# Three engines' programs for the turns of cold blocks: loops over turns written out in line

### Which function is being tuned?

```python
def _L0_gnn_ref(x, edge_val, W, b, edge_row, edge_col):
    support = x @ W + b
    deg = jax.ops.segment_sum(vals, cols, num_segments=n)   # with self edges
    xs = support * (deg ** -0.5)[:, None]
    msgs = xs[cols] * vals[:, None]
    agg = jax.ops.segment_sum(msgs, rows, num_segments=n)
    return agg * (deg ** -0.5)[:, None]

x = x + _L0_gnn_ref(_layernorm(x), edge_weight, W, b, src, dst)
x = x + _L0_ffn_ref(_layernorm(x)[None], ...)[0]
```

### Which lines change?

VectorE's, ScalarE's and TensorE's programs call a new function that runs all 32 turns in line, with the turn's number known when the program is built. TensorE's second program, for inputs whose hot edges don't fit (`gathered`, not taken with these inputs), keeps its loops, and so do SyncE and GpSimd.

```diff
+        def turns_in_line(turn):
+            for i in range(NI):
+                turn(i, i)
+
         def turns(eng, turn):
 
             for i in range(R0 + 1):
...
             act.wait_ge(s_degall, 1)
             act.wait_ge(s_cleared, 16 * ZCH * K)
-            turns(act, act_turn)
+            turns_in_line(act_turn)
             sums_out(NBC - 1, S4 - 1)
...
-            turns(dve, dve_turn)
+            turns_in_line(dve_turn)
...
             def pe_messages(gathered):
-                turns(pe, lambda i, like: pe_turn(i, like, gathered))
+                if gathered:
+                    turns(pe, lambda i, like: pe_turn(i, like, gathered))
+                else:
+                    turns_in_line(lambda i, like: pe_turn(i, like, gathered))
                 mix(NBC - 1, 1)
```

### What does the profiler show before the change?

How to read it: one execution, slowest core, us unless ns; L and a number is a source line. 1 busy time by engine, 2 the same in 40 slices (tenths; PEclk the granted TensorE clock), 3 DMA queues, 4 the chain that set the end, 5 groups by cost and what they waited for, 6 DMA issues and landing times.

```text
span 1656.1 us, 32622 instructions
## 1 busy us (share of the span) xinstructions
PE 1441.9 (87%) x8179; PEld 1168.6 (71%) x8179; DVE 1382.6 (83%) x4971; ACT 632.2 (38%) x1631; POOL 1066.0 (64%) x842
## 2 busy tenths in 40 slices
PE   5999967688998888999999899899945959999996
PEld 4777745455556666888878788788832429999996
DVE  5888878999999999998988989889724967777876
ACT  6777542221222222333333233332311655554443
POOL 6111138887777888888778777777882213666776
PEclk9999969989999998999999999999967979999998
DMA  9930067776566667777666666666669930000000
GB/s 299 411 124 0 1 187 90 91 108 81 76 82 87 89 90 100 97 100 100 94 89 93 89 91 91 92 89 93 93 74 249 334 114 1 26 25 25 25 25 29
DMA packets 156405, 167.86 MB, mean 101 GB/s; under 512 B 15477, under 2 KB 150306, under 8 KB 156296
## 3 DMA queue, kind: packets, MB, share of 16 engines
q0 software_dynamic: 73728, 67.14, 36.5%
q1 hardware_dynamic: 80704, 97.74, 17.8%
q10 hardware_dynamic: 1864, 1.85, 0.4%
HBM read 60.42 MB, written 106.12 MB: 101 GB/s over the span
## 4 chain that ended last, share of the span: by engine, by line
PE 46%; DMA 18%; issue 12%; DVE 11%; POOL 8%; ACT 2%; DVEq 1%; POOLq 1%; SPq 1%; ACTq 0%
DMA sums_d<-arena,rows_to 16%; PE bank L1880 8%; PE bank L1867 8%; POOL sums_d L681 7%; PE bank L1645 6%; PE bank L1759 5%; PE bank L1726 5%; PE bank L1748 3%; PE bank L1660 3%; PE bank L1716 2%; DVE hT L1238 2%; PE bank L1826 2%; DVE h L1294 2%; DVE h L1293 1%; DMA arena<-sums_d 1%
## 5 line engine op out<-in xcount | busy, mean ns | idle before, releaser
L681 POOL DMA_INDIRECT sums_d<-arena,rows_to x512 | 801.6, 1566 | 234.2 <-issue 111.1
L1726 PE MATMUL bank<-arena,hT 128*128 128x256 f32 x1024 | 267.2, 408 | 7.6 <-DMA arena<-table_d 7.6
L951 ACT COPY arena<-bank 128x512 f32<-128x512 f32 x256 | 150.1, 586 | 317.2 <-PE bank L1726 275.9
L648 POOL TENSOR_TENSOR rstd<-var,half_power 128x1 f32<-128x1 f32 (+2 forms) x87 | 62.9, 724 | 271.8 <-ACT var L880 139.7
L1726 PEld LDWEIGHTS bank<-arena,hT 128*128 128x128 f32 x1024 | 203.0, 207 | 35.2 <-issue 7.8
L1294 DVE TENSOR_SCALAR h<-iota,hT 128x128 f32<-128x128 f32 x539 | 197.8, 368 | 0.0
L1736 PE MATMUL bank<-h,hT 128*128 128x98 f32 (+2 forms) x544 | 155.7, 385 | 33.5 <-DVE h L1274 29.0
L942 ACT COPY hT<-bank 128x512 f32<-128x512 f32 x128 | 75.1, 586 | 276.7 <-PE bank L1716 276.0
L1759 PE MATMUL bank<-h 128*128 128x256 f32 x784 | 178.0, 378 | 0.0
L1716 PEld LDWEIGHTS bank<-hT 128*128 128x128 f32 x1024 | 140.9, 203 | 48.1 <-issue 34.7
L1293 DVE TENSOR_SCALAR h<-iota,hT 128x128 f32<-128x128 f32 x539 | 170.1, 316 | 0.0
(11 more groups left out here) (246 smaller groups left out, 2922.6 us busy)
## 6 DMA issues: line engine op xcount, KB each, us to landing
sums_d<-hT SPq DMA_DIRECT2D x40, 640.0 KB, 11.0
arena<-sums_d SPq DMA_DIRECT2D x96, 256.0 KB, 4.2
arena<-table_d SPq DMA_DIRECT2D x128, 128.0 KB
sums_d<-arena,rows_to POOLq DMA_INDIRECT x512
h<-table_d SPq DMA_DIRECT2D x56, 128.0 KB, 3.4
out_dram<-edge SPq DMA_DIRECT2D x12, 512.0 KB
table_d<-h SPq DMA_DIRECT2D x6, 896.0 KB, 4.2
x<-in_x_dram SPq DMA_DIRECT2D x5, 896.0 KB
```

What stands on the lines that cost most here:

```text
L681: pool.indirect_dma_start(out=sums_d[j], out_offset=bass.IndirectOffsetOnAxis(ap=rows_to[:, n, j:j + 1], axis=0), in_=sums[:, n * K + j, : ...
L951: nc.scalar.copy(sums[:, n * K + 2 * c:n * K + 2 * c + 2, :], bank[2 + c][:, :].rearrange("p (k n) -> p k n", n=D)).then_inc(s_sums, 1)
L1726: last = mm(bank[2 + c][:, (j % 2) * D:(j % 2 + 1) * D], mixT[:, n % 2, j, :], window[:, n * K + (j if gathered else 0), :], start=True, s ...
```

### How long did it take before?

| | |
|---|---|
| time before, median of 3 (lowest, highest) | 1655.09 us (1654.22, 1655.95) |
| the profiled execution's own time | 1657.74 us |
| its span in the profile | 1656.1 us |
| first to last scatter issued (start times) | 239.0 to 1249.3 us |
| PE (TensorE) busy | 1441.9 us, 87% |
| DVE (VectorE) busy | 1382.6 us, 83% |
| ACT (ScalarE) busy | 632.2 us, 38% |
| POOL (GpSimd) busy | 1066.0 us, 64% |
| mean granted clock of TensorE | 0.947 of full speed |

### What was predicted before the run?

GpSimd's scatters, 1.86 us each or 29.8 us a turn, were taken as the bound. With 40 to 45 us from the second loop and about 4.2 from the first, the sum was 1655 - 45 = 1610 us, range 1599 to 1630.

### What happened to the run time?

Run time went down by 2.6%.

| | before | after |
|---|---|---|
| time, median of 4 runs each | 1655.52 us | 1611.99 us (1610.86 to 1612.68) |
| span of the profiled execution | 1656.1 us | 1611.0 us |
| first and last scatter issued | 239.0, 1249.3 us | 239.1, 1203.5 us |
| VectorE starts turn 16, turn 30 | 706.5, 1170.1 us | 702.8, 1120.3 us |
| first scatter of turn 16, of turn 30 | 731.4, 1191.1 us | 727.0, 1145.5 us |

The ratio is 0.9738 (95% interval 0.9727 to 0.9750): 43 us, 2.6% faster. The starts of turns are read from the timeline by VectorE's first mask of a block (L1235 in the kernel before, L1239 in the one after).

A forecast was written before the change was run, and what follows sets the result against it.

The forecast's parts named there:

- GpSimd's pace is the floor: Turns in line, 600 to 740 us: GpSimd is the bound, issuing scatters at 1.86 us each, 29.8 us a turn.
- the second loop gives back 52 us at most, 40 to 45 likely: Second loop: at GpSimd's pace throughout 7 x (67.1 - 59.7) = 52 us back; 40 to 45 with VectorE, TensorE binding some blocks.
- TensorE stands 15.7 us by itself: TensorE, 770 to 1210 us: stands of 15.7 us, beside VectorE's 27.2 us, that go once programs are in line.
- the first loop is worth one return, 4.2 us: First loop: its one return gives about another 4.2 us, though neighbours woven with ranking and packing may keep that.
- The rival, more instructions to bring in: VectorE in line: a 4.2 us stand on each of 16 turns, not 7 returns; 38 us more, 1693 us; slower: 0.03.

### Why was the prediction right, and where its steps were wrong?

**Outcome.** 1610 us was forecast, 1599 to 1630 as the range; 1611.99 us was measured. The direction, the bound and the size held. The sum took off 45 us, where its own terms, 40 to 45 for the second loop and 4.2 for the first, give 44 to 49; 43.5 was measured.

**Main cause.** VectorE's program, not the other two engines', set the pace of the second loop (turns 16 to 29). With VectorE alone in line the kernel took 1611.7 us, the whole gain; with ScalarE and TensorE in line and VectorE in loops 1654.8 us, none of it. VectorE's turns 16 to 29 took 463.6 us in the loop and 417.5 in line, 46.1 us, from two sources of nearly the same size. The prediction named both, but read a size only for the stands:

- Returns. Each of six returns to a body of 477 instructions left VectorE standing for 4.2 to 4.6 us, about 26 us. With the body cut to about 317 instructions a return cost 0.6 us, turns 16 to 29 took 443.0 us (21.1 us less than with the long body, ScalarE and TensorE in line in both), and from 707 to 1130 us the instruction queues carried 26 packets where they carried 60. The stand is the wait for the body's beginning to be brought in again: at each of the six returns of the kernel before, VectorE's sequencer did nothing for 3.45 to 3.9 us after the loop's branch, and two instruction packets of 8 KB arrived meanwhile; with the short body it went on after 0.25 to 0.27 us, and no packet arrived. The Trainium skill, "Advanced Engine Details and Errata", section "ISA Cache", states 32 KB in two lines of 256 instructions for the engines but TensorE. The runs agree as far as they go, since the stand was there at 477 instructions (499 with the semaphore waits that stand by themselves), which fit into two such lines only if they begin near the start of one, and nearly absent at 317. The Trainium skill, "Advanced Engine Details and Errata", section "Control Flow Timing", gives a compare-and-branch about 108 ns. Here a return of the second loop left VectorE idle for 0.6 us with the short body and for up to 4.6 with the long one, so a loop isn't priced by its branch.
- Register work. With the addresses and semaphore values of turns 16 to 28 from registers and no loop at all on VectorE, its turns took 30.9 to 31.5 us and the kernel 1626.4 us, 14.4 us over the changed kernel for 13 turns. In line, while ahead of the scatters, a turn takes 29.1 to 29.4 us. Three of a turn's four blocks have 22 masks each for hot edges (the trace has 1,078 for 49 tiles; the 44 expected for the short body was twice too many), and these hide their register operations: from such a block's first instruction to its last mask it was 7.5 to 8.0 us in the loop and in line alike. What shows is the end of the block, where two instructions of 0.16 us follow each other and the second waits for the first and for four counts of scatters, against register values: 0.46 us from one to the next, in every block, against 0.18 us in line. The rest of the 2 us or so a turn stands ahead of the next block's first mask (1.0 to 1.1 us from the second short instruction to that mask in a block with hot-edge masks, 0.9 in line) and in the fourth block, which has no masks for hot edges.

**Step: GpSimd's pace is the floor.** Right. The prediction read a scatter each 1.86 us, 29.8 us a turn, from the stretch in line (141.8 / 76 is 1.87, which changes nothing); after the change GpSimd does so in all turns of the former second loop (29.8 to 30.0 us) and waits 2.7 us for sums from 770 to 1210 us where it waited 51.0. It is a close bound: while it was still ahead of the scatters, VectorE took 29.1 to 29.4 us a turn.

**Step: the second loop gives back 52 us at most, 40 to 45 likely.** Right in size, 41.2 us at the scatters; the reason was partly wrong. It was to fall short since VectorE and TensorE would become the bound in some blocks. They didn't. GpSimd waited 3.4 us for sums in all these turns. The upper figure was too large: it took the 67.1 us of one iteration seven times, but the loop returns six times (4.2 us less), and three other iterations were 0.8 to 1.1 us shorter. So VectorE lost 46.1 us and not 52. Of these, 4.9 us never reached GpSimd: VectorE was 24.9 us ahead of the scatters at turn 16, and in the loop this lead shrank to 21.0, while in line it grew from 24.2 to 25.2 us. That 40 to 45 us came out is in part luck: a discount for the wrong reason on an upper figure that was too large.

**Step: TensorE stands 15.7 us by itself.** Wrong. These waits were listed with no cause at a weight load; the matmul behind it is listed in the same view of the kernel before as waiting 16.1 us for VectorE's masks:

```profile
PE bank L1705 <- DVE hT L1235: 16.1, 9, 2.1
```

With TensorE's loops kept and VectorE in line, nothing was lost, and no wait without a cause is listed at that weight load any more.

**Step: the first loop is worth one return, 4.2 us.** Right in size (4.7 us) by coincidence, wrong in mechanism. VectorE starts turn 6 after that loop's only return with no idle time, and its sequencer goes on 0.3 us after the branch. Its body has 291 instructions. The blocks there took 8.7 to 9.0 us with registers and mostly 8.2 to 8.5 without, eight blocks of about 0.6 us: register work. A body made longer by 260 small memsets brought a stand of 1.4 us at this return. There the sequencer did nothing for 3.1 us after the branch, near the 3.45 to 3.9 of the second loop; masks still queued hid the rest from VectorE.

**The rival, more instructions to bring in.** It had the program in line stand at each turn, 1693 us. Wrong: VectorE shows no stand without a cause from 770 to 1210 us. Code that runs straight on was there when it was wanted. More instructions do come in over all (0.50 MB from 707 to 1130 us against 0.36 MB before), but not for VectorE. With VectorE alone in line the packets on queue q14 fell from 38 to 17 in that stretch, with 3 on q8 in both: the long body, brought in anew at each pass, took more packets than the program in line.

**What stays open.** At which length of a body the stand begins, between 317 and 477 instructions, was not measured. The split is not exact either: the short body kept 6 x 0.6 us of returns, so of VectorE's 46.1 us some 24 belong to returns and 22 to register work, and in line its turns already wait a little for GpSimd (5.1 us from 703 to 1120 us), so against a faster GpSimd the register work might come out larger. TensorE is busy for 414.4 of the 418.4 us of these turns after the change; what it would allow beyond GpSimd's pace was not tested. Which engine's instructions a packet carries isn't recorded; it is read from the queue that empties when VectorE's body is short.

### To carry to other kernels

A loop on an engine that is near the bound is to be read twice: at its return (idle time ahead of the body's first instruction, put down to nothing, and the time from the sequencer's branch to its next instruction) and between short instructions that wait on semaphores with register values; masks of 0.27 to 0.33 us hid register work here, instructions of 0.16 us didn't. A program in line takes away both; a shorter body took away the returns alone (1634.7 us here, against 1612.0 in line). Either is worth doing on the one engine that sets the pace: here, VectorE alone in line gave all of the gain. What it can give is bounded by the next engine's pace, read from a stretch where that engine doesn't wait.

### What was not expected of the hardware?

- A return left VectorE standing for 4.2 to 4.6 us at a body of 477 instructions and 0.6 us at about 317. From the branch to the sequencer's next instruction it was 3.45 to 3.9 us at 477, 3.1 at 552, and 0.25 to 0.31 at 317 and 291.
- Register work of under 0.1 us an operation (57 to 94 ns for those ahead of a block's first mask) cost nothing visible among masks of 0.27 to 0.33 us, and 0.28 us a block between instructions of 0.16 us; with the blocks' beginnings it came to about 2 us a turn (30.9 to 31.5 us against 29.1 to 29.4).
